# First pass of a fused conditional projection and mixture of low-rank experts: h in two halves of two chunks over four banks, inner dimension in two groups

**Profiler page.** How to read it: one execution, slowest core, us unless ns; L and a number is a source line. 1 busy time by engine, 2 the same in 40 slices (tenths; PEclk the granted TensorE clock), 3 DMA queues, 4 the chain that set the end, 5 groups by cost and what they waited for, 6 DMA issues and landing times.

```text
span 772.6 us, 10492 instructions
## 1 busy us (share of the span) xinstructions
PE 715.3 (93%) x3385; PEld 595.6 (77%) x3385; DVE 488.5 (63%) x757; ACT 237.4 (31%) x456; POOL 167.3 (22%) x141
## 2 busy tenths in 40 slices
PE   4697999999999999999997739999999999999997
PEld 4585887888878878788786627888888888888885
DVE  3569539356383573744825497777777777777773
ACT  4345326134162342523513542222222222222220
POOL 2530203002021030110300002333333333333332
PEclk9899999999999999999999978999999999999999
DMA  9952343442633524435321434666666666666643
GB/s 265 321 168 75 123 139 131 140 135 96 169 111 116 170 104 132 132 126 138 121 76 61 163 118 150 220 221 224 223 217 226 213 230 219 220 223 226 221 165 106
DMA packets 83672, 128.10 MB, mean 166 GB/s; under 512 B 18458, under 2 KB 51234, under 8 KB 81570
## 3 DMA queue, kind: packets, MB, share of 16 engines
q1 hardware_dynamic: 75024, 125.26, 50.0%
q10 hardware_dynamic: 8594, 2.17, 1.4%
HBM read 77.07 MB, written 50.33 MB: 165 GB/s over the span
## 4 chain that ended last, share of the span: by engine, by line
PE 78%; DVE 11%; issue 6%; ACT 1%; DMA 1%; POOL 1%; ACTq 1%; DVEq 0%; POOLq 0%; SPq 0%
PE x_ps L1285 21%; PE h_ps L1201 21%; PE w_ps L1285 15%; PE w_ps L1224 7%; PE y_ps L1179 6%; PE x_ps L1224 6%; DVE gs L763 1%; DVE tb_l L760 1%; DVE ga_l L760 1%; PE y_ps L1274 1%; DVE ysum L773 1%; DVE org_f L760 1%; DVE blk L763 1%; DVE yg L791 1%; DVE up_raw L760 1%
## 5 line engine op out<-in xcount | busy, mean ns | idle before, releaser
L459 POOL TENSOR_TENSOR blk<-blk,blkx 128x512 f32<-128x512 f32 x64 | 97.9, 1530 | 288.4 <-DMA blkx<-in_x_dram 159.4
L1285 PE MATMUL x_ps<-tb_h,ba_h 128*128 128x512 f32 x256 | 100.7, 393 | 15.1 <-DVE blk L763 14.1
L763 DVE TENSOR_TENSOR blk<-w_ps,blk 128x512 f32<-128x512 f32 x96 | 65.9, 687 | 60.7 <-PE w_ps L1285 31.6
L1201 PE MATMUL h_ps<-yq_h,down_h 128*128 128x512 f32 x256 | 101.8, 398 | 0.9 <-ACT ones_r L499 0.9
L1285 PE MATMUL x_ps<-tb_h,ba_l 128*128 128x512 f32 x256 | 100.1, 391 | 0.0
L1285 PE MATMUL x_ps<-tb_l,ba_h 128*128 128x512 f32 x256 | 100.1, 391 | 0.0
L1201 PE MATMUL h_ps<-yq_h,down_l 128*128 128x512 f32 x256 | 99.7, 390 | 0.0
L1201 PE MATMUL h_ps<-yq_l,down_h 128*128 128x512 f32 x256 | 99.7, 390 | 0.0
L843 DVE TENSOR_TENSOR g<-h_ps,coef 128x512 f32<-128x512 f32 x32 | 22.1, 691 | 117.7 <-PE h_ps L1201 98.2
L433 POOL TENSOR_TENSOR yq_l<-y_full,yq_h 128x512 fp32r<-128x512 f32 x32 | 46.4, 1451 | 198.6 <-ACT yq_h L499 198.6
L499 ACT ACTIVATE y_full<-y_ps 128x512 f32<-128x512 f32 x58 | 34.6, 596 | 163.9 <-PE y_ps L1179 163.9
(11 more groups left out here) (91 smaller groups left out, 1242.4 us busy)
## 6 DMA issues: line engine op xcount, KB each, us to landing
x_sb<-in_x_dram SPq DMA_DIRECT2D x32, 512.0 KB, 4.1
y_dram<-y_full SPq DMA_DIRECT2D x64, 256.0 KB, 2.7
r_dram<-blk SPq DMA_DIRECT2D x64, 256.0 KB, 2.4
yb<-y_dram SPq DMA_DIRECT2D x32, 512.0 KB, 7.6
blk<-r_dram SPq DMA_DIRECT2D x16, 1024.0 KB, 6.8
blkx<-in_x_dram SPq DMA_DIRECT2D x32, 512.0 KB, 6.9
out_dram<-blk SPq DMA_DIRECT2D x64, 256.0 KB, 3.9
x_sb<-in_L_ffn_W_org_dram SPq DMA_DIRECT2D x8, 512.0 KB, 3.6
```

Source lines behind the costliest of these rows:

```text
L459: pool.tensor_tensor(blk[p % 3][:, b, :], blk[p % 3][:, b, :], blkx[:, h, n, :], ALU.add).then_inc(x_added, 1)
L763: nc.vector.tensor_tensor(dst, a, b, ALU.add).then_inc(done, 1)
L1201: mm = nc.tensor.matmul(h_ps[:, m % 2, :], down[w][:, k, m * P:(m + 1) * P], yq[s][:, k, :], start=(k == 0 and i == 0), stop=(k == KC - 1 ...
L1285: mm = nc.tensor.matmul(bank, ba[s][n][:, k, :], tb[w][n][:, k, :], start=(first and k == 0 and i == 0), stop=(k == 3 and i == 2), skip_gr ...
```

**Timings so far.**

| what | before |
|---|---|
| device time, median of 3 runs | 775.73 us (775.24 to 776.08) |
| span of the profiled execution | 772.6 us |
| TensorE matmul busy | 715.3 us, 93% |
| VectorE busy | 488.5 us, 63% |
| ScalarE busy | 237.4 us, 31% |
| GpSimd busy | 167.3 us, 22% |
| DMA | 128.10 MB, mean 166 GB/s |

**Reference program.**

```python
W = weights[condition]                                   # x is (64, 64, 1024)
y = jnp.einsum('bct,bcd->bdt', x, W)                     # one 64x64 matrix for each batch row
base = jnp.einsum('bsi,oi->bso', y, W_org)               # 1024 x 1024
q = jnp.einsum('bi,ki->bk', y.mean(axis=1), Wq)
scores = jnp.einsum('bk,ek->be', q, lora_keys) / math.sqrt(K)
coeffs = jax.nn.softmax(scores, axis=-1)                 # 8 experts
h = jnp.einsum('bsi,eir->bser', y, lora_down)            # rank 64 each, 512 in all
delta = jnp.einsum('be,bser,ero->bso', coeffs, h, lora_up)
out = x + base + delta
```

**Modification.** A group's h is now made in two halves a of two chunks: half 0 in the two banks of x_ps, half 1 in those of h_ps. Within a half, the first four inner blocks (r = 0) are run for both chunks, then two y pieces of the next group, then the other four blocks (r = 1). The gate matmuls follow the first part of h; scores come after half 0 of the same group, and sums, scores and softmax of a group stand at its beginning on VectorE and ScalarE instead of at the end of the group before. The semaphores of the y splits are by r instead of by engine; from the second group on VectorE forms all low parts of y. GpSimd has three buffers of converted weights instead of two. The down loads go out on SyncE behind x, the up loads between stores of y. A few copies and sums of the up stage stand in another order. The constant of ones is written by GpSimd without a copy.

```diff
--- before.py
+++ after.py
@@ -116,9 +116,8 @@
         cw_sb = small("cw_sb", [P, 4, BT, C])
-        cws = small("cws", [P, 2, BT, 2, C // 2])
+        cws = small("cws", [P, 3, BT, 2, C // 2])
         ident = small("ident", [P, P])
-        ones = small("ones", [P, P])
         ones_r = small("ones_r", [P, P], F32R)
@@ -295,6 +294,9 @@
+            def load_down(n):
+                sp.dma_start(raw_piece(n).rearrange("p a k r -> p (a k) r"), down_v[n]).then_inc(down_loaded[n], 16)
             def load_up(n):
@@ -344,14 +346,30 @@
...
             load_x(3)
+            load_down(0)
+            load_down(1)
             sp.dma_start(wq_raw[:, :], wq).then_inc(wq_loaded, 16)
-            for m in range(4):
-                load_cw(4 + m)
-                load_x(4 + m)
-            for n in range(EC):
-                load_up(n)
-            for n in range(8):
-                store_y(n)
+            load_cw(4)
+            load_x(4)
+            load_down(2)
+            load_down(3)
+            store_y(0)
+            store_y(1)
+            load_cw(5)
+            load_x(5)
+            load_up(0)
+            load_up(1)
+            store_y(2)
+            store_y(3)
+            load_up(2)
+            load_up(3)
+            store_y(4)
+            store_y(5)
+            store_y(6)
+            store_y(7)
+            for t in (6, 7):
+                load_cw(t)
+                load_x(t)
             for q in range(NQ):
@@ -425,21 +443,19 @@
...
         def _(pool):
-            def split_y(n):
-                t = n // 2
-                i = t % 4
-                pool.wait_ge(y_hi, n + 1)
-                pool.tensor_tensor(yq[1][:, 4:8, i * P:(i + 1) * P], y_full[:, n % 8, :, :],
-                                   yq[0][:, 4:8, i * P:(i + 1) * P], ALU.subtract).then_inc(y_lo_pool, 1)
+            def split_y(t):
+                pool.wait_ge(y_hi[1], t + 1)
+                pool.tensor_tensor(yq[1][:, 4:8, t * P:(t + 1) * P], y_full[:, 2 * t + 1, :, :],
+                                   yq[0][:, 4:8, t * P:(t + 1) * P], ALU.subtract).then_inc(y_lo[1], 1)
...
                 pool.wait_ge(cw_loaded[i], 16 * BT * (t // 4 + 1))
-                if t >= 2:
-                    pool.wait_ge(y_done, 2 * (t - 1))
-                pool.tensor_copy(cws[:, t % 2, :, :, :],
+                if t >= 3:
+                    pool.wait_ge(y_done, 2 * (t - 2))
+                pool.tensor_copy(cws[:, t % 3, :, :, :],
                                  cw_sb[:, i, :, :].rearrange("p b (d h) -> p b h d", h=2)).then_inc(cw_ready, 1)
@@ -461,29 +477,30 @@
...
             pool.memset(ident[:, :], 0.0).then_inc(first_steps, 1)
-            pool.memset(ones[:, :], 1.0).then_inc(first_steps, 1)
+            pool.memset(ones_r[:, :].bitcast(F32), 1.0).then_inc(first_steps, 1)
             pool.wait_ge(first_steps, 2)
...
             turn_cw(1)
-            split_y(1)
             turn_cw(2)
-            split_y(3)
             turn_cw(3)
-            split_y(5)
-            split_y(7)
-            for n in range(1, DP):
-                split_down(n)
+            turn_cw(4)
+            split_down(1)
+            for t in range(4):
+                split_y(t)
+            turn_cw(5)
+            split_down(2)
+            split_down(3)
             for q in range(NQ - 1):
-                for m in range(4):
-                    turn_cw(4 * (q + 1) + m)
-                    if q == 0 and m == 1:
-                        split_up(P2, 2)
-                    if q == 0 and m == 2:
-                        split_up(P3, 3)
-                for i in range(4):
-                    split_y(8 * (q + 1) + 2 * i + 1)
+                if q == 0:
+                    turn_cw(6)
+                    split_up(P2, 2)
+                    turn_cw(7)
+                    split_up(P3, 3)
+                else:
+                    for m in range(4):
+                        turn_cw(4 * (q + 1) + m)
             for p in range(NP):
@@ -508,8 +522,8 @@
-                    act.wait_ge(y_summed, n - 7)
-                    act.wait_ge((y_lo_dve, y_lo_pool)[r], t - 3)
+                    act.wait_ge(y_summed, max(n - 7, 8))
+                    act.wait_ge(y_lo[r], t - 3)
                     act.wait_ge(y_stored[n % 8], 16 * (n // 8))
@@ -518,8 +532,9 @@
...
                 if n >= 8:
-                    act.wait_ge(h_done, EC * (n // 8))
-                copy(yq[0][:, 4 * r:4 * r + 4, i * P:(i + 1) * P], y_full[:, n % 8, :, :], y_hi)
+                    act.wait_ge(*((h_part, n // 8) if r == 0 else (h_done, EC * (n // 8))))
+                copy(yq[0][:, 4 * r:4 * r + 4, i * P:(i + 1) * P], y_full[:, n % 8, :, :], y_hi[r])
@@ -574,8 +589,8 @@
-                    act.wait_ge(y_lo_dve, T)
-                    act.wait_ge(y_lo_pool, T)
+                    act.wait_ge(y_lo[0], T)
+                    act.wait_ge(y_lo[1], T)
                     act.wait_ge(y_summed, 2 * T)
@@ -600,39 +615,30 @@
...
             act.dma_start(keys_sb[:, :], lora_keys).then_inc(keys_loaded, 16)
-            load_down(0)
             act.wait_ge(cond_loaded, 16)
...
             load_cw(3)
-            split_down(0)
             copy_y(0)
-            load_down(1)
             split_y(0)
-            split_y(1)
             copy_y(2)
             split_y(2)
-            split_y(3)
-            load_down(2)
             copy_y(4)
             split_y(4)
-            split_y(5)
-            load_down(3)
+            split_down(0)
             copy_y(6)
             split_y(6)
-            split_y(7)
             split_down(1)
-            act.wait_ge(first_steps, 3)
-            copy(ones_r[:, :], ones[:, :], ones_copied)
-            split_z(0)
+            for t in range(4):
+                split_y(2 * t + 1)
             split_down(2)
-            exps(0)
             split_down(3)
+                split_z(q)
                 if more:
@@ -660,9 +667,11 @@
...
                     split_up(P7, 3)
-                if q == 0:
                     split_up(P5, 3)
                 if more:
+                    split_y(n)
+                    split_y(n + 2)
+                    split_y(n + 4)
                     copy_y(n + 6)
@@ -673,51 +682,43 @@
...
                 take_r(j0, 0, P1, r1_ready)
-                hi_sum(j0, P3, 3)
-                if more:
-                    split_y(n)
-                    if q == 0:
-                        split_up(P4, 4)
+                if more:
+                    split_y(n + 6)
                 else:
...
                 hi_block(j1, P1, 0, 0)
+                hi_sum(j0, P3, 3)
+                if q == 0:
+                    split_up(P4, 4)
                 take_r(j0, 2, P6, r2_ready)
                 hi_block(j0, P4, 1, 1)
-                if more:
-                    split_y(n + 1)
-                else:
+                if not more:
                     take_org(4)
+                take_r(j0, 3, P5, r4_ready)
                 hi_sum(j1, P6, 1)
-                take_r(j0, 3, P5, r4_ready)
-                if more:
-                    split_y(n + 2)
-                    split_z(q + 1)
-                else:
+                if not more:
                     take_org(5)
...
                 hi_sum(j1, P5, 0)
+                take_r(j0, 1, P3, c12_ready)
+                if more:
+                    split_y(n + 1)
+                hi_sum(j1, P7, 2)
                 if more:
                     split_y(n + 3)
-                take_r(j0, 1, P3, c12_ready)
-                hi_sum(j1, P7, 2)
-                if more:
-                    split_y(n + 4)
                 else:
...
                 take_r(j1, 2, P6, r2_ready)
-                if more:
-                    split_y(n + 5)
-                else:
+                if not more:
                     take_org(7)
...
                 if more:
-                    split_y(n + 6)
-                    exps(q + 1)
+                    split_y(n + 5)
                 else:
@@ -770,16 +771,18 @@
...
                 dve.wait_ge(*copied(n))
+                if n >= 8:
+                    dve.wait_ge(yg_ready, n // 8)
                 nc.vector.tensor_reduce(ysum[:, 4 * r:4 * r + 4, BT * (t % 4):BT * (t % 4) + BT],
             def split_y(n):
-                i = (n // 2) % 4
-                dve.wait_ge(y_hi, n + 1)
-                sub(yq[1][:, 0:4, i * P:(i + 1) * P], y_full[:, n % 8, :, :],
-                    yq[0][:, 0:4, i * P:(i + 1) * P], y_lo_dve)
+                t, r = n // 2, n % 2
+                i = t % 4
+                dve.wait_ge(y_hi[r], t + 1)
+                sub(yq[1][:, 4 * r:4 * r + 4, i * P:(i + 1) * P], y_full[:, n % 8, :, :],
+                    yq[0][:, 4 * r:4 * r + 4, i * P:(i + 1) * P], y_lo[r])
@@ -841,7 +844,7 @@
...
                 nc.vector.tensor_tensor(g32[:, :, m, :].rearrange("p w (b d) -> p w b d", d=C),
-                                        h_ps[:, m % 2, :].rearrange("p (w b d) -> p w b d", w=2, d=C),
```

(188 more changed lines are left out.)

**Outcome.** The kernel now needs 1.7% less time.

| what | after |
|---|---|
| device time, median of 4 runs | 761.68 us (759.43 to 767.39); before 775.9 us |
| ratio after to before | 0.9831, 95% interval 0.9807 to 0.9854 |
| span of the profiled execution | 757.6 us |
| TensorE matmul busy | 710.0 us, 94% |
| VectorE / ScalarE / GpSimd busy | 489.7 / 239.2 / 127.4 us |

The account below looks back on a forecast made before the run. TensorE was taken to set the pace in the first pass. Savings of 6.3 (groups) + 4 (opening) + 1.2 (first up stage) = 11.5 us, less 1 for bank waits, gave 10.5 us, so 765.2 us, range 760.0 to 770.5.

Parts of the forecast that it names:

- the opening: Start of the kernel: 8 us lost at a TensorE stop and slow y matmuls, mostly removed; 4 us net saved.
- The stops of a group: Groups 1 to 6: TensorE's waits of 0.62 us (ScalarE's copy) and 0.43 us (VectorE's add) go, saving 6.3 us.
- The start of h: Opening: h needs two down-projection chunks and both halves converted first, so starts near 26 us, 2.5 to 3 later.
- The 6.21 us stop: Opening: TensorE's stop after h began, plus slow y matmuls, costs 8 us; converted weights and reordered x load remove most.
- The first group's up stage: First group's up projection, idle 3.74 and 1.67 us behind a full VectorE: 1 to 2 us saved.
- Waits at the bank changes: Group changes: new waits for the last copy out of x_ps cost, say, 1 us of the gain.

**Why the prediction was right, and where its steps were not.**

It forecast 765.2 us in a range of 760.0 to 770.5; measured were 761.68 us. That the number lies in the range is in part luck. By the profiled spans the groups brought 3.6 us more than forecast (9.9 for 6.3), the last group, which was not counted, brought 2.4 us, and 1 us set aside for bank waits was not needed; against that the opening up to the first up product brought 1.3 us instead of 4.

**The main cause.** The kernel is 14.2 us faster mainly because each group no longer has gate sums, scores and softmax in its up stage: a group lasts 48.12 us instead of 49.78 us, six times, 9.9 us. A kernel with the old two banks and old order of h, in which only ScalarE's copy was put ahead and the gate work was moved beside h, had the same 48.12 us and took 762.95 us (ratio 0.9846, 0.9822 to 0.9869, against 0.9831, 0.9807 to 0.9854 for the whole change). The four banks, the two groups of the inner dimension and the y splits given to VectorE add nothing to that in these groups. Moving only the copy gave nothing (775.43 us), so the gate work is what counted, though it was not moved without the copy. In the opening the rest of the change, taken together, gives 3.08 us: with the gates alone moved the second group's h began at 85.98 us, in the kernel before at 86.06 and in the kernel after at 82.98. Which part of it does this was not run.

**The stops of a group: place right, reason half right, size too small.** The forecast took the shown idle times, 0.62 and 0.43 us, and six times 1.05 us as 6.3 us. Saved were 9.9 us. The idle time shown is counted from the end of the last matmul's row (172.76 + 0.39 = 173.15 us), while matmuls in a stream start 0.23 us apart. From start to start the kernel before has 1.02 us instead of 0.23 us across the first stop (matmuls at 172.76 and 173.78 us), and the next distance is 0.33 us instead of 0.23:

```profile
172.54 0.39 PE L1224 MATMUL x_ps<-tu_h,ga_l 128*128 128x512 f32 x1
172.76 0.39 PE L1224 MATMUL x_ps<-tu_l,ga_h 128*128 128x512 f32 x1
173.78 0.50 PE L1224 MATMUL x_ps<-tu_h,ga_h 128*128 128x512 f32 x1 [0.62 <-ACT blk L499]
174.11 0.39 PE L1224 MATMUL x_ps<-tu_h,ga_l 128*128 128x512 f32 x1
```

The first stop thus cost 0.9 us and the second, by the same count (starts at 175.04, 175.87 and 176.20 us), 0.7 us: 1.6 us of the 1.66 us that a group became shorter.

The forecast also gave each stop its own reason, a late copy behind a wait for a sum, and an add behind the gate sums. Both waits are in the trace of the kernel before:

```profile
172.82 0.42 ACT L499 ACTIVATE ga_h<-gs 128x256 fp32r<-128x256 f32 x1 [2.29 <-DVE gs L760]
173.15 0.58 ACT L499 ACTIVATE blk<-x_ps 128x512 f32<-128x512 f32 x1
173.38 1.11 DVE L791 TENSOR_TENSOR yg<-ysum,gate 128x512 f32<-128x512 f32 x1
174.53 0.69 DVE L798 TENSOR_REDUCE z<-yg 128x64 f32<-128x512 f32 x1
175.13 0.68 DVE L763 TENSOR_TENSOR blk<-w_ps,blk 128x512 f32<-128x512 f32 x1
```

But putting these instructions ahead did not save them. The copy ahead alone moved the stop to the add (1.38 us) and left 775.43 us; the add ahead of the gate sums alone made the kernel slower, 778.61 us; both left 774.98 us. What counted was that the gate work stood in this stretch at all: 1.8 us of gate sums on VectorE, and, with both moved ahead, ScalarE waiting 2.09 us for their result, while TensorE ends a product every 1.36 us (six matmuls) whose bank ScalarE or VectorE has to empty.

**The start of h: wrong.** The forecast had h start near 26 us, as it needed two chunks of the down projection. It started at 18.26 us, 4.84 us sooner than before. The step that failed is what h has to wait for. The wait for the down projection stands inside the loop over the two chunks: the first needs chunk 0 only, and the second began at 21.40 us, right after GpSimd's 2.41 us for chunk 1 (18.84 to 21.25 us). Nor does it need both halves of yq: the wait is for the half r = 0, and GpSimd made its splits of the other half from 21.20 us on, behind the start of h. The 1.7 us of gate matmuls, ahead of h in the kernel before, now follow its first part (24.21 to 25.91 us). Besides, y began at 6.94 us instead of 8.89 us and ran nearly without a gap. In the kernel before a converted weight had waited behind GpSimd's y split:

```profile
14.12 1.28 POOL L433 TENSOR_TENSOR yq_l<-y_full,yq_h 128x512 fp32r<-128x512 f32 x1 [4.14 <-ACT yq_h L499]
15.34 0.29 POOL L442 COPY cws<-cw_sb 128x128 f32<-128x128 f32 x1
```

That the down loads, now behind x, let the first weights land sooner is read from the two traces alone; no run isolated it.

**The 6.21 us stop: gone, and another in its place.** The forecast counted the stop and the slow y matmuls behind it as 8 us, which is right (6.21 and about 1.7), and 4 us net. The stop went: the converted weight for which y waited was made at 34.74 us, behind GpSimd's split of the last chunk of the down projection, and is now made at 18.57 us, ahead of all of them. But the forecast did not see that the second half of h would wait for the scores. This new stop is 6.39 us, and the matmuls behind it, at a granted clock of 0.50, took some 2.7 us more. At the first up product only 1.3 us were left (60.23 to 58.93 us). The scores' reduction stands on VectorE behind a split that waits for ScalarE, and that waits for the up load (timeline of the kernel after):

```profile
37.70 2.00 ACT L513 ACTIVATE tu_h<-up_raw 128x1024 fp32r<-128x1024 f32 x2 [8.22 <-DMA up_raw<-in_L_ffn_lora_up_dram]
38.78 1.23 DVE L761 TENSOR_TENSOR tu_l<-up_raw,tu_h 128x1024 fp32r<-128x1024 f32 x1 [6.97 <-ACT tu_h L513]
40.04 1.23 DVE L761 TENSOR_TENSOR up_raw<-up_raw 128x1024 f32<-128x1024 f32 x1
41.19 0.28 DVE L811 TENSOR_REDUCE ssb<-h_ps 128x64 f32<-128x128 f32 x1
```

Putting the softmax ahead of that split removed the stop and gave 758.46 us; the wait in the up stage, 2.64 us in the kernel after, then was 5.98 us.

**The first group's up stage: right.** Forecast 1 to 2 us, measured 1.8 us (25.83 to 24.05 us from its first product to the next group's h). Its four stops (1.15, 2.60, 1.22 and 0.45 us) have become one of 2.64 us. Part of that gain was lost again, as the granted clock was 0.83 instead of 1.00 from 60 to 70 us.

**Waits at the bank changes: counted at 1 us, none was there.** The wait for the last copy out of x_ps showed in no group.

**The last group: left out.** It saved 2.36 us in the profiled executions, and most of that may be the clock and not the change. Before, two blocks of eight transposes took 1.94 us instead of 1.06 us, and the granted clock was 0.83 from 420 to 430 and from 430 to 440 us; after, all three blocks took 1.06 us, and the clock was 1.00 in all four windows from 400 to 440 us. The kernel with the softmax put ahead, whose last group has the same code as the kernel after, had one slow block of 1.94 us, and its last group took 60.88 us instead of 59.37. How often the clock falls there was not measured; the four runs of the kernel after spread over 8 us, and the longest had the lowest mean granted clock, 0.969 against 0.982.

**What to carry to other kernels.**

When TensorE stops for several helpers in one stage, ask how much work the helpers (the engines that prepare and empty its tiles) have there, not only which instruction comes first: moving one ahead may only pass the stop on. Work with slack (here gates) belongs beside a stage in which the helpers are idle, and an instruction that waits for a load should not stand ahead of one that releases the next matmuls. Price a stop by the distance of matmul starts, not by the idle time shown.

**What the runs showed of the hardware.**

A VectorE add of two SBUF tensors (128x256) took 1.51 us beside a GpSimd subtraction and 0.42 us without it; it ended 0.27 us after GpSimd's (172.05 and 172.32 us). With the subtraction moved to VectorE the same adds took 0.42 us throughout, and a group fell by 0.64 us net. The Trainium skill, "SBUF — State Buffer", section "Who interferes with whom", says that a VectorE instruction with two SBUF inputs contends with a GpSimd instruction that reads SBUF, over a shared port pair that is an exclusive lock. The trace agrees: the add began 0.19 us behind the subtraction and ended only after it.

A long stop also cost clock. After 6.39 us in which TensorE stood idle, the granted clock was 0.50, and its matmuls started 0.43 us apart instead of 0.23 for 5.7 us; a stop of 0.62 us in a later group left the clock at 1.00.
